# A recommender tower in fp32: the loads of the last two tables moved up, and the last tile's products cut into parts of 32 and 96 samples

**Profile.** How to read it: one execution, slowest core, us unless ns; L and a number is a source line. 1 busy time by engine, 2 the same in 40 slices (tenths; PEclk the granted TensorE clock), 3 DMA queues, 4 the chain that set the end, 5 groups by cost and what they waited for, 6 DMA issues and landing times.

```text
span 116.6 us, 3542 instructions
## 1 busy us (share of the span) xinstructions
PE 103.4 (89%) x1436; PEld 85.5 (73%) x1436; DVE 75.6 (65%) x203; ACT 73.4 (63%) x182; POOL 72.4 (62%) x80
## 2 busy tenths in 40 slices
PE   4498999999988969599999999699996998996992
PEld 4154768778666659399978898589885986996990
DVE  3399999999999999999970176801489112487011
ACT  5983079998855735999937079953499614386111
POOL 3777777777777777867777777777777760000000
PEclk9999999999999999999999999999999999999999
DMA  2999989693476999322202212112222110000000
GB/s 67 287 250 235 240 200 243 149 236 83 109 210 158 216 227 237 79 51 60 56 24 63 55 45 68 51 49 63 55 55 65 48 45 23 6 8 0 0 0 1
DMA packets 6078, 12.00 MB, mean 103 GB/s; under 512 B 2525, under 2 KB 3041, under 8 KB 6046
## 3 DMA queue, kind: packets, MB, share of 16 engines
q1 hardware_dynamic: 3772, 7.10, 24.8%
q0 software_dynamic: 2272, 4.66, 16.4%
q10 hardware_dynamic: 18, 0.02, 0.1%
HBM read 11.62 MB, written 0.00 MB: 100 GB/s over the span
## 4 chain that ended last, share of the span: by engine, by line
DVE 44%; PE 34%; issue 12%; ACT 3%; POOL 2%; DMA 2%; ACTq 1%; DVEq 0%
DVE one_hot L545 30%; PE mlp L743 14%; DVE pairs L391 5%; PE gram L713 5%; DVE hot_part L554 4%; PE gram L705 3%; PE tp L654 3%; DVE pairs L386 2%; POOL emb L336 2%; DMA emb<-in_tbl,ids_sb 2%; ACT w_pair L471 2%; PE gram L685 2%; PE mlp L758 2%; PE tp L758 2%; PE gram L758 2%
## 5 line engine op out<-in xcount | busy, mean ns | idle before, releaser
L336 POOL DMA_INDIRECT emb<-in_tbl,ids_sb x71 | 71.4, 1006 | 22.5 <-issue 21.0
L685 PE MATMUL gram<-one_hot,hot_part 125*128 125x512 f32 (+1 forms) x152 | 38.8, 408 | 0.8 <-DVE hot_part L554 0.8
L545 DVE TENSOR_SCALAR one_hot<-hot_rel 125x512 fp32r<-125x512 f16 (+1 forms) x76 | 34.3, 451 | 4.1 <-ACT hot_rel L403 1.8
L685 PEld LDWEIGHTS gram<-one_hot,hot_part 125*128 125x128 f32 x152 | 28.9, 200 | 8.4 <-DVE hot_part L554 1.9
L431 ACT COPY vecT<-tp 128x384 f32<-128x384 f32 (+3 forms) x29 | 20.3, 787 | 1.5 <-PE tp L654 1.3
L743 PE MATMUL mlp<-pairs,w_pair 128*128 128x128 f32 x160 | 19.1, 276 | 1.9 <-DVE pairs L391 1.9
L743 PEld LDWEIGHTS mlp<-pairs,w_pair 128*128 128x128 f32 x160 | 18.3, 192 | 2.3 <-issue 2.2
L415 ACT CAST hot_part<-hot_tab 125x1024 fp32r<-125x1024 f32 (+2 forms) x9 | 9.4, 1049 | 11.7 <-PE gram L685 7.9
L391 ACT COPY pairs<-gram 27x80 f32<-27x80 f32 x68 | 14.7, 216 | 0.9
L391 DVE COPY pairs<-gram 27x80 f32<-27x80 f32 x60 | 14.5, 241 | 0.9
L713 PE MATMUL gram<-vecT 128*32 128x26 f32 x768 | 11.1, 194 | 3.0 <-issue 1.3
(11 more groups left out here) (49 smaller groups left out, 67.4 us busy)
## 6 DMA issues: line engine op xcount, KB each, us to landing
hot_tab<-in_tbl SPq DMA_DIRECT2D x7, 448.0 KB
emb<-in_tbl,ids_sb POOLq DMA_INDIRECT x71, 3.1
hot_tab<-in_tbl SPq DMA_DIRECT2D x2, 560.0 KB
w_dense<-in_W_top SPq DMA_DIRECT2D x2, 256.0 KB
w<-in_W_top SPq DMA_DIRECT2D x1, 512.0 KB
hot_tab<-in_tbl SPq DMA_DIRECT2D x7, 52.0 KB
dense<-in_r_dense_features SPq DMA_DIRECT2D x1, 256.0 KB, 7.9
hot_tab<-in_tbl SPq DMA_DIRECT2D x2, 65.0 KB
```

The source lines that it names most:

```text
L336: nc.gpsimd.indirect_dma_start(emb[:, t % 2, COLD.index(f), :], None, tables[f], bass.IndirectOffsetOnAxis(ids_sb[:, t, f:f + 1], 0)).then ...
L545: nc.vector.tensor_scalar(one_hot_of(k, c), hot_rel[:, k % RELS, 0:wide(k)], float(c), None, ALU.is_equal).then_inc(one_hot_set, 1)
L685: last = nc.tensor.matmul(hot_psum(k), hot_part[:, k % 2, part, c, :], one_hot_of(k, c), start=(part, c) == steps[0], stop=(part, c) == st ...
```

**Old kernel.**

| what | value |
|---|---|
| median of 3 runs | 119.57 us (118.48 to 120.84) |
| the profiled execution, its own time | 118.85 us |
| its span in the trace | 116.6 us |
| granted TensorE clock | 1.00 of full in the whole span |
| busy: TensorE matmuls, VectorE, ScalarE, GpSimd | 103.4, 75.6, 73.4, 72.4 us |
| GpSimd's 71 gathers (L336) | 71.4 us busy, 21.0 us of issue between them |
| mean time of one gather | 1006 ns |

**Reference program.**

```python
def reference(dense, ids, tbl_0..tbl_25, W_top1, b_top1, W_top2, b_top2, W_top3):
    # dense 512x128; ids 512x26; tables of 1000 to 125000 rows of 128; all float32
    e = stack([tbl_f[ids[:, f]] for f in range(26)], axis=1)      # 512 x 26 x 128
    sd = einsum('bfd,bd->bf', e, dense)                           # 26 products with the dense vector
    ss = einsum('bfd,bgd->bfg', e, e)
    pairs = ss[:, iu, ju]                                         # 325 pairs above the diagonal
    z = concatenate([dense, sd, pairs], axis=1)
    h = concatenate([z, dense], axis=1)                           # 512 x 607
    h = maximum(h @ W_top1 + b_top1, 0)                           # 512 wide
    h = maximum(h @ W_top2 + b_top2, 0)                           # 256 wide
    return h @ W_top3                                             # 512 x 1
```

**Patch.** The load of the eighth table (number 7 of `load_hot`) is issued ahead of the last five short row loads of `w1_pair`, and that of the ninth behind the loads of `w1_dense`; before, both stood at the end, behind the fills of the gaps in `pairs`. The weights of layers 2 and 3 are issued once tile 0's second `grams` is done, and tile 0's lone row goes ahead of them. In the last tile the two parts of the products hold 8 and 24 pairs of matmuls (32 and 96 samples) where they held 16 and 16 (64 and 64). Both parts now run one behind the other, with `layer1_dense(3)` behind them and not between them; 7 filling matmuls (`busy`) follow in place of 9.

```diff
@@ -55,6 +55,7 @@
     GPB = 16
     NG = GPT // GPB
     PITCH = QUAD
+    LAST_PARTS = [(0, GPB // 2), (GPB // 2, GPT)]
     BANKS = 4
     BANK_OF = [[0, 1], [2, 3], [0, 1]]
     NR = QUAD - NV
@@ -90,7 +91,7 @@
 
     ON_SCALAR = [[range(3), range(2)]] + [[range(2), range(2)]] * (NT - 1)
     ON_SCALAR_BY = [len(s) for of_tile in ON_SCALAR for s in of_tile]
-    BUSY = 9
+    BUSY = 7
 
 
     ONES_BY = [sum(HCS[:k]) for k in range(NH + 1)]
@@ -190,8 +191,7 @@
         tp = [ps(f"tp{i}", [P, 4, P]) for i in range(2)]
         grams_all = ps("gram", [P, BANKS, GPB, PITCH])
         gram = [grams_all[:, i] for i in range(BANKS)]
-        two_banks = [grams_all[:, 2 * g:2 * g + 2].rearrange("p b g x -> p (b g x)")
-                     .rearrange("p (g x) -> p g x", x=2 * PITCH) for g in range(NG)]
+        by_two = grams_all[:].rearrange("p b g x -> p (b g x)").rearrange("p (g x) -> p g x", x=2 * PITCH)
         mlp = [ps(f"mlp{i}", [P, 4, P]) for i in range(2)]
 
         ids_in = sem("ids_in")
@@ -255,6 +255,11 @@
                 sp.dma_start(into[0:HS], table[0:HS]).then_inc(hot_tab_in[k], 16)
                 sp.dma_start(into[HS:HP], table[HS:HP]).then_inc(hot_tab_in[k], 16)
 
+            def lone_to(t):
+                sp.wait_ge(lone_set, t + 1)
+                sp.dma_start(pairs[LONE_ROW:LONE_ROW + 1, NC - 1, t * P:(t + 1) * P],
+                             lone[:, turn(t)]).then_inc(lone_in[t], 16)
+
             for k in range(LOADS):
                 if k == LOADS - 1:
                     sp.dma_start(dense[:], r_dense_features.rearrange("(p t) d -> p t d", t=NT)).then_inc(dense_in, 16)
@@ -276,6 +281,7 @@
 
             sp.dma_start(w1_pair[LONE_ROW:LONE_ROW + 1, NC - 1, :], W_top1[row:row + 1, :]).then_inc(w1_in, 16)
             row += 1
+            load_hot(7)
             for x in range(NK, F - 1):
                 first = max(x + 1, NV - NR)
                 n = F - first
@@ -290,6 +296,7 @@
             sp.dma_start(w1_dense[:, 1], W_top1[W_top1.shape[0] - D:, :]).then_inc(wd_in, 16)
             sp.dma_start(w1_pair[ONE:ONE + 1, NC - 1, :], b_top1.rearrange("(o n) -> o n", o=1)).then_inc(w1_in, 16)
 
+            load_hot(8)
             for j in range(1, SPG):
                 gap = slice(QUAD * j + NV, QUAD * (j + 1))
                 chunks = slice(1 if j == 1 else 0, NC - 1 if j == SPG - 1 else NC)
@@ -298,16 +305,14 @@
             sp.wait_ge(ones_set, 1)
             sp.dma_start(pairs[ONE:ONE + 1, NC - 1, :].rearrange("o (t b) -> o t b", t=NT),
                          ones_row[:].unsqueeze(1).to_broadcast([1, NT, P])).then_inc(gaps_in, 16)
-            for k in range(LOADS + len(ROWS_AHEAD), NH):
-                load_hot(k)
+            lone_to(0)
+            sp.wait_ge(gram_done, NG)
             sp.dma_start(w2[:], W_top2.rearrange("(k p) n -> p k n", p=P)).then_inc(w23_in, 16)
             with nc.allow_non_contiguous_dma(reason="two short columns"):
                 sp.dma_start(w3[:], W_top3.rearrange("(k p) o -> p (k o)", p=P)).then_inc(w23_in, 16)
                 sp.dma_start(b2[:], b_top2.rearrange("(k p) -> p k", p=P)).then_inc(w23_in, 16)
-            for t in range(NT):
-                sp.wait_ge(lone_set, t + 1)
-                sp.dma_start(pairs[LONE_ROW:LONE_ROW + 1, NC - 1, t * P:(t + 1) * P],
-                             lone[:, turn(t)]).then_inc(lone_in[t], 16)
+            for t in range(1, NT):
+                lone_to(t)
             sp.wait_ge(y_set, NT)
             sp.dma_start(out.rearrange("(o b) n -> o (b n)", o=1), y[:].rearrange("o p t -> o (p t)")).then_inc(y_out, 16)
             sp.wait_ge(y_out, 16)
@@ -371,13 +376,14 @@
         def block_of(t, g, s, rows):
 
             if t == NT - 1:
-                return two_banks[g][QUAD * s:QUAD * s + rows, :, s % 2 * F:(s % 2 + 1) * F]
+                return by_two[QUAD * s:QUAD * s + rows, slice(*LAST_PARTS[g]), s % 2 * F:(s % 2 + 1) * F]
             return gram[BANK_OF[t][g]][QUAD * s:QUAD * s + rows, :, 0:F]
 
         def samples(t, g, s):
+            if t == NT - 1:
+                at = t * P + s // 2 * 2 * GPT
+                return slice(at + 2 * LAST_PARTS[g][0] + s % 2, at + 2 * LAST_PARTS[g][1], 2)
             at = t * P + g * GPB * SPG
-            if t == NT - 1:
-                return slice(at + s // 2 * 2 * GPB + s % 2, at + (s // 2 + 1) * 2 * GPB, 2)
             return slice(at + s * GPB, at + (s + 1) * GPB)
 
         def copy_extra(copy, t, g, s, j):
@@ -698,11 +704,11 @@
                     pe.wait_ge(h2_set, N2 * min(t - 1, NT - 2))
                     pe.wait_ge(y_set, t - 1)
                 if t == NT - 1:
-                    for i in range(GPB):
+                    for i in range(*LAST_PARTS[g]):
                         for half in range(2):
-                            b = samples(t, g, 2 * half).start + 2 * i
+                            b = t * P + 2 * GPT * half + 2 * i
                             two = slice(b, b + 2)
-                            last = nc.tensor.matmul(two_banks[g][P // 2 * half:P // 2 * (half + 1), i, 0:2 * F],
+                            last = nc.tensor.matmul(by_two[P // 2 * half:P // 2 * (half + 1), i, 0:2 * F],
                                                     vecT[:, two, :].rearrange("p b s -> p (b s)"),
                                                     vecT[:, two, 0:F], start=True, stop=True)
                     last.then_inc(gram_done, 1)
@@ -841,8 +847,8 @@
             layer3(2)
 
             grams(3, 0)
+            grams(3, 1)
             layer1_dense(3)
-            grams(3, 1)
             busy(BUSY, tp[0][:, 0])
             layer1_pairs(3, 0)
             layer1_pairs(3, 1)
```

**Effect.** Change in run time: -0.5%.

The changed kernel takes 118.01 us as the median of 20 runs, the kernel before 118.83 us in its 20. The ratio is 0.995, with a 95% interval of 0.9926 to 0.9974: faster by half a per cent, about 0.6 us. The ratio leaves out the runs in a slower state (186.75 us for one of the changed kernel's), so it is not quite the quotient of the medians. The profiled execution took 117.77 us with a span of 115.5 us (118.85 and 116.6 before).

A forecast was written before the change was run, and what follows sets the result against it. The prediction took the gathers to set the tail's start and counted only the tail: 0.95 us from the products less 0.42 us for wider copies, about 0.5 us off 119.57, giving 119.0 us, range 117.7 to 120.0.

The forecast's parts named there:

- The tail is where the change counts: Last tile, after the last gather: of two stretches that change, only this one was said to reach the kernel's end.
- The dense part's leaving brings the end of the products 0.95 us forward: Last tile on TensorE: without dense matmuls between them, two products of 2.08 us end near 103.1, not 104.0.
- The wider copies give back 0.42 us: VectorE's second set of copies in the last tile, 1.5 times as wide: 416 more elements at 1.0 ns each.
- The first set of copies is done before the second may start: VectorE in the last tile: the first set, about 2.5 us from 100.1, was said to end before the second starts.
- The sum of about 0.5 us: Whole kernel: 0.95 us won on the products less 0.42 us for wider copies, taken off 119.57 us.
- The earlier tables give nothing: Middle of the kernel: up to 3.2 us of ScalarE's wait for table 7 goes, counted as no gain at the end.
- The gathers set when the tail starts.: GpSimd's unbroken gathers: last issued at 94.74, its rows copied by 98.82, the last tile's products starting at 98.91.
- The way to the slower side: Middle of the kernel: more gathers stretch inside VectorE's long subtractions, tail 0.8 us later, end 119.9 us; over 2% slower 0.03.

**Why the prediction was right, and where a step of it was not.**

The forecast was 119.0 us in a range of 117.7 to 120.0, half a microsecond less than before; measured were 118.01 us against 118.83 us, a ratio of 0.995 (0.9926 to 0.9974). The forecast stood on 119.57 us, the median of only 3 runs of the kernel before. Of the 1.0 us between 119.0 and 118.01 that starting point makes up 0.74 us; the range was wide enough to take it.

The main cause of the gain is the last tile's products and their copies, after the last gather. Before, TensorE ran the first half of the products, 1.1 us of dense matmuls, and the second half, and VectorE's second set of copies, the last thing ahead of the pair matmuls, started 5.22 us behind the first product. With both parts of the products back to back it starts at 3.99 us, and as it now has 96 samples and not 64, it takes 3.42 us in place of 2.98. Together the pair matmuls start 1.23 - 0.44 = 0.79 us sooner (the rows give 0.78 us). With the tail's change alone, the loads as before, the kernel had a ratio of 0.9916 (0.9891 to 0.9942) and the same 7.55 us from the first product to the first pair matmul; with the loads' change alone it had 1.0003 (0.9971 to 1.0035) and 8.34 us.

Point by point:

- The tail is where the change counts. Right, as the two halves of the change run alone show.
- The dense part's leaving brings the end of the products 0.95 us forward. Right in kind, too small: it is 1.23 us. The forecast took two products of 2.08 us each for the new order, but busy times of neighbouring groups overlap in the trace. From the first part's start to the dense part's start is 100.92 - 98.91 = 2.01 us before, and the dense part takes 102.00 - 100.92 = 1.08 us from start to start. After, both parts together take 102.50 - 98.62 = 3.88 us to the start of the dense part, 0.14 us less than 2 x 2.01; why one group is that much shorter than two is not shown. 1.08 and 0.14 make 1.22 of the 1.23 us.
- The wider copies give back 0.42 us, at 1.0 ns an element. Right: 0.44 us, with 202 ns for a copy of 40 elements and 284 ns for one of 120. The Trainium skill, "VectorE: DVE Perf Modes", in the section on the TRN2 errata, gives 120 cycles and, without a perf mode, one an element at 0.96 GHz for a copy from PSUM to SBUF; an estimate from it is 167 ns and 250 ns. The measured slope of 1.03 ns an element agrees with it, and the fixed part of these strided copies measured some 35 ns more.
- The first set of copies is done before the second may start. Right, with little to spare: VectorE waited 0.24 us for the second products. With two equal parts and the dense part behind them it never waits; there the 3 us first set ends at 5.11 us, and the second set starts at 5.14 us although its products have been ready for over a microsecond, so the dense part's new place without the new cut gives 0.07 us in the trace (ratio 0.9977, 0.9948 to 1.0006, not clear of nothing). With the new cut but the dense part between, VectorE waits 1.47 us, and the kernel is slower than before (1.0034, 1.0007 to 1.0061). In the traces the one half of the tail's change alone wins 0.07 us, the other loses 0.44 us, and both together win 0.78.
- The sum of about 0.5 us. The mechanism was right and one term, the 0.95 us, was too small: the same sum with 1.23 us is 0.79 us, and 0.79 / 118.8 is 0.7%. The two timings of the whole change gave 0.995 and 0.9936, the tail alone 0.9916.
- The earlier tables give nothing, because the gathers don't come earlier. The nothing was right, the reason was not the nearest one. ScalarE did start table 7 2.5 us sooner with the loads moved alone, but VectorE, which writes the one-hot matrices without a pause and subtracts behind them, is at 42.61, 47.24 and 53.79 where it was at 42.62, 47.25 and 53.80. TensorE came sooner to its last look-up and waited there 1.16 us in place of 0.28. The gain is gone at 60 us, and what TensorE waits for there is VectorE and no gather.
- "The gathers set when the tail starts." This step failed as it was put. In the kernel before, the chain of work that ended last runs through VectorE for 44% of the span, through TensorE for 34% and through GpSimd for 2%. With one gather of tile 2 left out, the last gather was issued at 93.53 in place of 94.57, and the last tile's products still started at 98.69 (98.65 with all gathers). Behind the middle, TensorE waits for gathered rows once, 0.93 us at 89.66, for the third group of the last tile. But only some tenths behind that stands VectorE's set of copies of tile 2, and the pair matmuls wait for both. The gathers and the work of the tiles are nearly balanced (a gather less is worth 0.1 to 0.2 us), and the last gather itself is not on the path. What the tail's start does go with is VectorE's first subtraction: in seven of the eight profiles it comes 88.7 to 88.9 us behind it, and in the eighth, with the late table told below, 89.1. That is read from the traces, and no run moved that subtraction on purpose. The forecast didn't suffer, as the change touches neither.
- The way to the slower side, in which long subtractions of VectorE meet more gathers. It exists but is smaller than the 0.8 us feared. In the profile with the tail's change alone, ScalarE began on table 7 1.24 us later than before, for want of the table, and VectorE's subtraction behind it started at 47.52 in place of 47.25. One gather then took 1.61 us where it took 1.29 before, and the last one was issued at 95.03 against 94.74; the tail started 0.21 us late, and the kernel was still faster. Whether the subtraction or the gather carried the delay on is not told apart. It also shows what the old order of the loads risks: before, ScalarE was done with table 7 at 46.26, 1.0 us ahead of VectorE's subtraction, so a table later than that costs time. In the times this is not seen (1.0003 with the loads moved alone).

What stays open: both profiles of the whole change start the tail at 98.62 and 98.65, that of before at 98.91. In the two, VectorE's first subtraction begins at 9.77 and 9.78, in the other six kernels at 9.98 to 10.06, and a gather that runs into it takes 1.07 or 1.08 us in place of 1.49 or 1.50. Four of those six have the new order of the loads too, so that order is not what makes it; whether it is chance can't be told from one profile each. No run isolated the 9 or 7 fillers, but in the traces they end at 106.28 before and 105.22 after, 0.8 us ahead of VectorE's copies both times, so the pair matmuls do not wait for them.

**What to carry to other kernels.**

Where a last stage is a producer in two parts with copies behind each, the end is the later of two chains: all products plus the last part's copies, and the first part's products plus all copies. Moving foreign work out from between the parts shortens only the first of them. A smaller first part shortens only the second, and makes the first longer, as the last part's copies grow. So here the first step alone won 0.07 us, the second alone lost 0.44 us, and both together won 0.78 us. And an engine that is never idle, as GpSimd here, is not thereby what the end waits for: ask which of its results is waited for, by how much, and what stands right behind that wait.

**What the runs showed of the hardware.**

A gather's issue on GpSimd takes 0.94 us at best, but one that starts well inside VectorE's subtraction of two tensors in SBUF lasts until 0.8 to 0.9 us after the subtraction's end. The timeline of the kernel before:

```profile
58.42 1.49 DVE L554 TENSOR_TENSOR hot_part<-hot_tab,hot_part 125x1280 fp32r<-125x1280 f32 x1
...
59.04 1.70 POOL L336 DMA_INDIRECT emb<-in_tbl,ids_sb  x1 [0.30 <-issue]
```

The subtraction ends at 59.91 and the gather at 60.74, 0.83 us later. The gather at 48.26 took 1.29 us, until 0.81 us after a subtraction that ended at 48.74; the one at 36.99 took 1.36 us (0.82 us after the end), and the one at 10.70 took 1.49 us (0.91). One that started at 41.44, only 0.02 us after a subtraction had begun, took 0.94 us and was not held up. The Trainium skill, "SBUF — State Buffer", in the section "Who interferes with whom", says that a VectorE instruction with two inputs in SBUF contends with a GpSimd instruction that reads SBUF. By that rule these gathers, whose row numbers lie in SBUF, would be held up, and the trace agrees. The same section reports a probe in which `tensor_tensor`, the instruction of this subtraction, did not stall a DMA issued from GpSimd, and infers that it takes only the read interface where the generation of descriptors needs the write interface. For these indirect DMAs the trace says otherwise: four of them took 1.29 to 1.70 us in place of 0.94.
